# Source-score picks spread four at a time, and the last gathered block moved behind the stage boundary, in a two-layer graph attention kernel

### Which function is being tuned?

```python
# two rounds of: x += GAT(layernorm(x), src, dst); x += MoE_FFN(layernorm(x))
# N = 3750 nodes, 60000 edges sorted by dst, 512 features, 8 heads of 64
z = einsum('ni,hoi->nho', h, Wfc)
s_src, s_dst = einsum('nho,ho->nh', z, a_src), einsum('nho,ho->nh', z, a_dst)
e = leaky_relu(s_src[src] + s_dst[dst])           # one score for each edge and head
# layer 1 only: e = e * (1 + et_emb[edge_type]) * edge_weight
ex = exp(e - segment_max(e, dst)[dst])
alpha = ex / segment_sum(ex, dst)[dst]
out = segment_sum(alpha[:, :, None] * z[src], dst)
```

### Which lines change?

The 48 pair steps are ordered block by block (six blocks of 512 columns, eight steps each) in place of two phases over all chunks. The masked results of four steps are kept (`z` grows from 2 to 4 slots), and one spread round handles the four: four f32 matmuls with 32 output rows each, into four different 32-row parts of one bank, in place of four matmuls with 128 output rows. The source lists are laid out in that order, loaded in 24 units of two steps into three slots. Only two blocks are gathered in `front`; the 32 indirect DMAs of the third are issued by GpSimd in the softmax, and TensorE turns that block there, ahead of projection unit 18 (layer 0) or 4 (layer 1). VectorE waits for it before it adds the two scores. The layernorm statistics run two batches ahead instead of one, and ScalarE takes their roots earlier. The destination turns are moved to other steps.

```diff
-PHASES = 2
 WIDE_PICK = 2 * GE
-PB = NB_PE * GE // (PHASES * WIDE_PICK)
-SR = PB * WIDE_PICK
-PAIRS = PHASES * CH // 2 * PB
-ROUNDS = PHASES * CH // 2
+SUMS = NB_PE * GE // WIDE_PICK
+SPREADS = 4
+PAIRS = SUMS * CH // 2
+UNIT = 2
+ROW_UNITS = PAIRS // UNIT
+UW = UNIT * WIDE_PICK
+SRC_PER = 2 * PAIRS * WIDE_PICK // P
...
+ROOT_AT = (3, 1, 1, 1, 1)
...
-ROW_SLOTS = 2
-TURNS_AT = {**{15 + 2 * n: ("d", n) for n in range(GC - 3)}, 39: ("d", 12), 41: ("d", 13), 49: ("d", 14), 26: ("g", 0), 38: ("g", 1), 48: ("g", 2)}
+ROW_SLOTS = 3
+TURNS_AT = {**{15 + 2 * n: ("d", n) for n in range(GC - 2)}, 30: ("g", 0), 43: ("d", 14), 46: ("g", 1), 47: ("d", 13)}
+LAST_TURN = 18, 4
...
-        z = sb("z", [P, 2, D], F32)
-        tail = early[:, 2 * SR:].bitcast(F32)
+        z = sb("z", [P, SPREADS, D], F32)
...
-        sums = [k.ps[n] for n in (7, 2, 3, 4, 1, 7)]
+        sums = lambda b: k.ps[(7, 2, 3)[b % 3]]
+        pair_sum, pair_half, pair_group = (lambda m: m // (2 * SPREADS)), (lambda m: m // SPREADS % 2), (lambda m: m % SPREADS)
+        sum_at = lambda b: max((b + 1) * 2 * SPREADS, MODS_AT[-1] + 2 if layer == 1 else 0)
...
+        def pick(pool, i):
+
+            for j in range(J):
+                for c in range(CH):
+                    n = (i * J + j) * CH + c
+                    pool.indirect_dma_start(picked(i, j, c * H, H), None, k.src_scores[:, :],
+                                            bass.IndirectOffsetOnAxis(k.src_chunks[:, n:n + 1], 0)).then_inc(gathered[i * J + j], 16)
...
-                keys, tiles = (a.rearrange("(c f) -> c f", c=CH) for a in (k.src_key, k.src_tile))
-
-                def load_keys(r):
-                    phase, q = r // (CH // 2), r % (CH // 2)
-                    if r >= ROW_SLOTS:
-                        sp.wait_ge(onehot_ready, (r - ROW_SLOTS + 1) * PB * QUARTERS)
+                keys, tiles = (a.rearrange("(u a n) -> u a n", u=ROW_UNITS, a=2) for a in (k.src_key, k.src_tile))
+
+                def load_keys(u):
+                    if u >= ROW_SLOTS:
+                        sp.wait_ge(onehot_ready, (u - ROW_SLOTS + 1) * UNIT * QUARTERS)
+                    sp.dma_start(key_rows[u % ROW_SLOTS], keys[u].partition_broadcast(P)).then_inc(keys_loaded[u % ROW_SLOTS], 16)
+
+                def load_tiles(u):
+                    if u >= ROW_SLOTS:
+                        sp.wait_ge(mask_done, (u - ROW_SLOTS + 1) * UNIT)
                     for a in range(2):
-                        sp.dma_start(key_rows[r % ROW_SLOTS][:, a, :], keys[2 * q + a, phase * SR:(phase + 1) * SR].partition_broadcast(P)).then_inc(keys_loaded[r % ROW_SLOTS], 16)
-
-                def load_tiles(r):
-                    phase, q = r // (CH // 2), r % (CH // 2)
-                    if r >= ROW_SLOTS:
-                        sp.wait_ge(mask_done, (r - ROW_SLOTS + 1) * PB)
-                    for a in range(2):
-                        sp.dma_start(tile_rows[r % ROW_SLOTS][a * QT * H:(a + 1) * QT * H, :],
-                                     tiles[2 * q + a, phase * SR:(phase + 1) * SR].partition_broadcast(QT * H)).then_inc(tiles_loaded[r % ROW_SLOTS], 16)
+                        sp.dma_start(tile_rows[u % ROW_SLOTS][a * QT * H:(a + 1) * QT * H, :],
+                                     tiles[u, a].partition_broadcast(QT * H)).then_inc(tiles_loaded[u % ROW_SLOTS], 16)
...
+                for i in range(GS - 1):
+                    pick(pool, i)
...
-                    if b + 1 < NT // SBT:
-                        stats(b + 1)
+                    if b == 0:
+                        stats(1)
+                    elif b + 2 < NT // SBT:
+                        stats(b + 2)
                     norm(b, range(HNS, SBT))
+                    if b == 0:
+                        stats(2)
...
                 for m in range(PAIRS + 1):
                     between(m)
                     if m < PAIRS:
-                        r, b = m // PB, m % PB
-                        if b == 0:
-                            dve.wait_ge(keys_loaded[r % ROW_SLOTS], r // ROW_SLOTS * 32 + 32)
+                        u, at = m // UNIT, m % UNIT * WIDE_PICK
+                        if at == 0:
+                            dve.wait_ge(keys_loaded[u % ROW_SLOTS], u // ROW_SLOTS * 16 + 16)
                         for q in range(QUARTERS):
                             i = m * QUARTERS + q
                             if i >= OH:
                                 dve.wait_ge(selected, i - OH + 1)
-                            v.tensor_scalar(onehot[:, i % OH, :, :], key_rows[r % ROW_SLOTS][:, :, b * WIDE_PICK:(b + 1) * WIDE_PICK],
+                            v.tensor_scalar(onehot[:, i % OH, :, :], key_rows[u % ROW_SLOTS][:, :, at:at + WIDE_PICK],
                                             k.lanes[:, q:q + 1], None, ALU.is_equal).then_inc(onehot_ready, 1)
                     if m >= 1:
-                        r, b, u = (m - 1) // PB, (m - 1) % PB, (m - 1) % 2
-                        if b == 0:
-                            dve.wait_ge(tiles_loaded[r % ROW_SLOTS], r // ROW_SLOTS * 32 + 32)
-                        if m >= 3:
-                            dve.wait_ge(block_done, m - 2)
+                        n = m - 1
+                        u, at = n // UNIT, n % UNIT * WIDE_PICK
+                        if at == 0:
+                            dve.wait_ge(tiles_loaded[u % ROW_SLOTS], u // ROW_SLOTS * 32 + 32)
+                        if n >= SPREADS and pair_group(n) == 0:
+                            dve.wait_ge(block_done, n // SPREADS)
                         dve.wait_ge(selected, m * QUARTERS)
-                        v.scalar_tensor_tensor(masked[:, u, :], tile_rows[r % ROW_SLOTS][:, b * WIDE_PICK:(b + 1) * WIDE_PICK],
-                                               k.row_tile[:, 0:1], k.ps[5 + u][:, :], ALU.is_equal, ALU.mult).then_inc(mask_done, 1)
+                        v.scalar_tensor_tensor(masked[:, pair_group(n), :], tile_rows[u % ROW_SLOTS][:, at:at + WIDE_PICK],
+                                               k.row_tile[:, 0:1], k.ps[5 + n % 2][:, :], ALU.is_equal, ALU.mult).then_inc(mask_done, 1)
...
-                for m in range(max(turns_at) + 1):
+                def spread_round(r):
+
+                    b, half = r // 2, r % 2
+                    pe.wait_ge(mask_done, (r + 1) * SPREADS)
+                    if half == 0 and b >= 3:
+                        pe.wait_ge(sums_taken, b - 2)
+                    at = P - 2 * H - half * 2 * H
+                    for g in range(SPREADS):
+                        mm = nc.tensor.matmul(sums(b)[g * 4 * H:(g + 1) * 4 * H, :], k.spread[:, at:at + 4 * H], masked[:, g, :],
+                                              start=(half == 0), stop=(half == 1))
+                    mm.then_inc(block_done, 1)
+
+                for m in range(PAIRS + 1):
                     if m < PAIRS:
                         if m >= 2:
                             pe.wait_ge(mask_done, m - 1)
@@ -800,24 +825,16 @@
                                     mm = nc.tensor.matmul(k.ps[5 + m % 2][a * QT * H:(a + 1) * QT * H, :], parts[:, part, q, :], onehot[:, i % OH, a, :],
                                                           start=(q == 0 and part == 0), stop=(q == QUARTERS - 1 and part == 2))
                             mm.then_inc(selected, 1)
+                    if m >= 1 and pair_group(m) == 0:
+                        spread_round(m // SPREADS - 1)
                     side_work(m)
                     if m in turns_at:
                         turn_block(turn_order.index(turns_at[m]))
-                    if 1 <= m <= PAIRS:
-                        r, b = (m - 1) // PB, (m - 1) % PB
-                        phase, q = r // (CH // 2), r % (CH // 2)
-                        pe.wait_ge(mask_done, m)
-                        if phase == 1 and q == 0:
-                            if b == 0:
-                                if layer == 1:
-                                    pe.wait_ge(mod_read, MP)
-                                else:
-                                    pe.wait_ge(columns_taken, J)
-                            if b == PB - 1:
-                                pe.wait_ge(sums_taken, 1)
-                        at = P - 2 * H - q * 2 * H
-                        nc.tensor.matmul(sums[phase * PB + b], k.spread[:, at:at + P], masked[:, (m - 1) % 2, :],
-                                         start=(q == 0), stop=(q == CH // 2 - 1)).then_inc(block_done, 1)
+
+                if layer == 1:
+                    pe.wait_ge(mod_read, MP)
+                else:
+                    pe.wait_ge(columns_taken, J)
...
-                    if n % SBT == SBT - 1 and n // SBT + 1 < NT // SBT:
+                    if n % SBT == ROOT_AT[n // SBT] and n // SBT + 1 < NT // SBT:
...
-                def take_sums(phase):
-                    for b in range(PB):
-                        act.wait_ge(block_done, ((phase + 1) * (CH // 2) - 1) * PB + b + 1)
```

(150 more changed lines are left out.)

### Where does the old version spend its time?

The page is one execution under the profiler, slowest core; times in us unless marked ns, Lnnn a source line. Parts: engine busy times, 40 slices in busy tenths (PEclk is TensorE's granted clock), DMA queues, the critical chain, the costliest instruction groups (busy, mean ns, idle before and its releaser), DMA issues. The chain is left out here.

```text
span 3261.8 us, 39513 instructions
## 1 busy us (share of the span) xinstructions
PE 2817.2 (86%) x10116; PEld 1346.0 (41%) x10117; DVE 1961.3 (60%) x3419; ACT 659.8 (20%) x1097; POOL 1586.9 (49%) x1507
## 2 busy tenths in 40 slices
PE   6999888888887882699999699998888888666998
PEld 4444323222223552455554344443232222465665
DVE  6777866666665876623331356697666666765554
ACT  2001300000005651111111110032111111441333
POOL 4673177777770000244443047306777777203665
PEclk9999999999998885799999799999999999757999
DMA  7474477777771222256555548446777777455776
GB/s 264 99 124 144 146 208 209 209 208 209 209 208 60 78 78 78 62 132 149 152 146 127 160 131 159 96 142 195 210 211 210 211 211 211 144 212 123 123 128 106
DMA packets 341377, 512.24 MB, mean 157 GB/s; under 512 B 174186, under 2 KB 179546, under 8 KB 340582
## 3 DMA queue, kind: packets, MB, share of 16 engines
q0 software_dynamic: 115872, 317.04, 38.3%
q1 hardware_dynamic: 95926, 186.02, 16.8%
q10 hardware_dynamic: 129424, 7.21, 2.6%
HBM read 423.42 MB, written 86.70 MB: 156 GB/s over the span
## 5 line engine op out<-in xcount | busy, mean ns | idle before, releaser
L1192 POOL DMA_INDIRECT zg<-z_rows,src_groups x940 | 893.7, 951 | 424.7 <-issue 276.6
L1271 PE MATMUL bank<-zg,aggregate_onehot 128*128 x1888 | 941.8, 627 | 121.8 <-DVE zg L1239 113.3
L1239 DVE TENSOR_TENSOR zg<-zg,bank 128x1024 f32<-128x1024 f32 x470 | 573.7, 1221 | 425.9 <-DMA zg<-z_rows,src_groups 425.2
L1271 PEld LDWEIGHTS bank<-zg,aggregate_onehot 128*128 128x128 f32 x1888 | 307.8, 189 | 754.1 <-issue 747.5
L800 PE MATMUL bank<-alpha,front_table 128*64 128x512 bf16 x2304 | 270.6, 385 | 9.4 <-DVE alpha L666 9.4
L1174 ACT ACTIVATE acc<-bank 128x512 f32<-128x512 f32 x60 | 35.8, 597 | 1080.7 <-PE bank L1271 1080.7
L452 POOL DMA_INDIRECT front_d<-src_scores,src_chunks x192 | 204.2, 1064 | 58.5 <-issue 58.5
L2090 PE MATMUL bank<-exp_w,exp_h_t 128*117 128x512 f32 x512 | 225.7, 595 | 0.7 <-ACT exp_h_t L2037 0.7
L344 PE MATMUL bank<-zg,x 128*128 128x512 f32 x480 | 216.2, 606 | 5.3 <-PEq L360 4.7
L1944 POOL DMA_INDIRECT x_rows<-exp_y,exp_add_tok x64 | 136.4, 2131 | 159.0 <-DVE exp_y L1997 137.8
L2082 PE MATMUL bank<-exp_xg_t,exp_w 128*128 128x468 f32 x512 | 206.0, 561 | 0.7 <-ACT exp_xg_t L2026 0.7
(11 more groups left out here) (435 smaller groups left out, 3517.7 us busy)
## 6 DMA issues: line engine op xcount, KB each, us to landing
exp_w<-in_L_ffn_w SPq DMA_DIRECT2D x32, 1024.0 KB, 7.5
zg<-src_key SPq DMA_DIRECT2D x64, 384.0 KB
zg<-z_rows,src_groups POOLq DMA_INDIRECT x940, 3.7
zg<-src_tile SPq DMA_DIRECT2D x64, 192.0 KB, 3.7
exp_w<-in_L_ffn_W SPq DMA_DIRECT2D x2, 4096.0 KB, 17.8
x_rows<-x SPq DMA_DIRECT2D x10, 768.0 KB, 3.6
hn_rows<-zg SPq DMA_DIRECT2D x10, 768.0 KB, 3.5
x<-x_rows SPq DMA_DIRECT2D x5, 1536.0 KB, 13.5
```

Source lines behind the costliest of these rows:

```text
L1192: pool.indirect_dma_start(zg[:, r, j, :], None, k.z_rows[:, :], bass.IndirectOffsetOnAxis(k.src_groups[:, n:n + 1], 0)).then_inc(gathered[ ...
L1239: v.tensor_tensor(z, z, bcast_last(scales[:, at:at + J * H], DH), ALU.mult).then_inc(msg_ready, 1)
L1271: mm = nc.tensor.matmul(k.banks[:, bass.ds(bank, 1), :].rearrange("p a n -> p (a n)"), onehot_at(n)[:, j, :], zg[:, bass.ds(at, 1), j, :]. ...
```

### How fast was the old version?

| what | value |
|---|---|
| time, median of 3 runs | 3252.19 us (3250.85 to 3254.24) |
| profiled execution: its time, its span | 3263.52 us, 3261.8 us |
| TensorE, VectorE, GpSimd, ScalarE busy | 86%, 60%, 49%, 20% of the span |
| L800, the pick matmuls, both layers | 270.6 us busy, 2304 matmuls |
| L666, one-hots on VectorE | 384 of 488 ns |
| L675, masks on VectorE | 96 of 745 ns |
| L452, gathered picks on GpSimd | 204.2 us busy, 192 indirect DMAs |
| pick loop of layer 0, by the timeline | from 95.8 us to about 288 us |
| pick loop of layer 1, by the timeline | from about 1912 us to about 2108 us |

### Faster or slower?

The edit cost 0.93% of the run time.

The changed kernel takes 3287.51 us (median of 4 runs, 3280.8 to 3296.66) against 3253.22 us for the kernel before in the same comparison. The ratio is 1.0093 with a 95% interval of 1.0075 to 1.0111: slower by 0.9%, some 30 us by this estimate and 34.3 us by the two medians.

What follows compares the result with a forecast made beforehand. The prediction took TensorE to bound the pick loop. Its terms, a gain of 5 us in layer 0, a loss of 2 in layer 1 and 4 off for statistics, gave -7 us: 3245 us, range 3215 to 3260.

Steps and rivals of the forecast that it cites:

- cheaper spreads in the pick loops: Pick loops: 36 of 48 spreads vanish per layer, 38 us; 34 us kept in layer 0, 38 in layer 1.
- a gather behind the stage boundary: Softmax: the last 32 indirect DMAs delay layer 0's add by 29 us and cost layer 1 40 us.
- the boundary holds GpSimd: End of the front stage: GpSimd is held like the other engines, so its last 32 indirect DMAs start only afterwards.
- the other way that it named: Stage boundary: if GpSimd could run its picks before it, both loop gains stay whole, ending near 3185 us.
- what four spreads at once save in a steady step: Pick loop on TensorE: a round of four narrow spreads costs what one spread costs, 1.06 us.
- the length of the wait: Softmax start: 32 DMAs take 41 us, about 44 with landing, turn and copy; layer 1's handoff stands about 49 after it.
- what the loops give: Pick loops: 34 us saved in layer 0 and 38 us in layer 1.
- VectorE's bounds: Layer 0 pick loop: VectorE also makes the bounds and stalls TensorE for some 5 us.
- the statistics: Before the pick loops: earlier layernorm statistics take some 2 us off each layer.
- The stated way to the slower side: Pick loops: VectorE, stalled by bounds and later masks, limits shrinking to 28 us each; 44 us stay; near 3262 us.

### Why was the prediction wrong?

The prediction was 3245 us, a gain of 7 us, and the kernel became about 34 us slower at the median (3287.51 against 3253.22). The two mechanisms that it set against each other, cheaper spreads in the pick loops and a gather behind the stage boundary, both acted; the sizes of both were wrong, in the same direction.

**The main cause.** The 32 indirect DMAs of the last gathered block, moved behind the all-engine boundary that ends the front stage, hold up the softmax. GpSimd stood idle for 31.5 us ahead of the boundary in layer 0 and 44.9 us in layer 1, and issued them only afterwards. VectorE's add of the two scores moved from 14.8 to 55.5 us behind the boundary in layer 0, and from 15.0 to 62.4 in layer 1. With these DMAs alone put back in front of the boundary the kernel took 3235.37 us, a ratio of 0.9932 (0.9908 to 0.9956) to the kernel before (3259.6 us in that comparison), where the full change has 1.0093 (1.0075 to 1.0111).

**Right: the boundary holds GpSimd.** The prediction read this from one row, in which GpSimd's first gather behind another boundary had idled 48.39 us until that boundary opened. Here GpSimd idled 31.5 and 44.9 us in the same way, so the other way that it named, in which GpSimd makes these picks before the boundary and both loops keep their gain, did not come about. Its figure for that, 3185 us, does not follow from its own terms either: 34, 38 and 4 us off give 3176. And picks made ahead of the boundary have a cost that it did not name. With the 32 DMAs put back into the front stage, which took 3235.37 us, GpSimd ended last in layer 0: its last DMA ended at 276.4 us, the boundary opened at 284.9, and the add stood at 304.9 us beside 305.1 in the kernel before. Only layer 1 kept its gain.

**Right: what four spreads at once save in a steady step.** It said that one round of four narrow spread matmuls costs what one wide spread costs, 1.06 us, so four steps save 3.2 us. Measured: a round of eight records takes 1.06 us, and four steps with one transpose of a block take 11.96 us where four steps without one took 15.08. No run changed the spreads alone; this is read from the traces. The Trainium skill, in "TensorEngine Tiling (Array Packing)", section "Key Properties", says that different tiles can load weights and multiply in parallel; the trace agrees, with 1.06 us for eight records of 32 output rows, as one full-width spread took.

**Wrong: the length of the wait.** The prediction put 44 us from the boundary to the gathered block turned and copied, at 1.27 us a DMA, and in layer 1 49 us to the handoff, the small matmuls behind VectorE's first scan; the block was copied and the add began 55.5 us behind the boundary in layer 0, and layer 1's handoff came after 56.6. The step that failed is the pace: it took GpSimd's pace from stretches in which VectorE ran other work. In the changed kernel the first DMA stands beside the 8.15 us scan and takes 8.88 us, and in layer 0 the third stands beside VectorE's next pass, of 4.22 us, and takes 4.57. That is 7.9 + 3.6 = 11.5 us more in layer 0, where the add came 40.7 us late in place of 29, and 7.9 us in layer 1, where it was 47.4 in place of 40. With the scan made to wait until the gather had ended, every one of the 32 DMAs took 0.94 to 0.96 us in both layers, and the 32 took 40.0 us in layer 0, so VectorE's operations beside them are the cause. The Trainium skill, in "SBUF — State Buffer", section "SBUF: two separate sides", describes a port pair that VectorE and GpSimd share as an exclusive lock, held for a whole instruction while the other blocks; among VectorE's operations it counts those with two SBUF inputs, against a GpSimd operation that reads SBUF. The trace agrees in its times, since the scan has two such inputs, the 8.88 us DMA ended 0.8 us after the scan did (270.6 and 269.9 us), and the scan itself kept its 8.15 us. That this lock is the reason no run here shows.

**Wrong: what the loops give.** The prediction took 34 and 38 us off the two pick loops; they gave 26.0 and 29.2. In layer 1 it applied the saving to all 48 steps. Eight of them run in a chain in which VectorE waits for the matmul of the edge-type factors (2.1 to 2.2 us in each); they take 5.10 us each before and after, and the stretch over them went from 41.35 to 42.65 us in place of 6.4 us less. In layer 0 it gave VectorE's bounds as the reason for a loss of 5 us; over the last 28 steps, where most of the bounds are made, the loop lost only 2.3 of the 22.4 us hoped for. The larger loss is one that it did not name: the faster loop reached the first transposes of the destination scores before their data, with waits of 3.74 us for the loads and 3.26 us for ScalarE's copy, and the four steps there took 23.94 us in place of 17.20. This is read from the trace; no run moved these transposes.

**Not shown: the statistics.** It counted 2 us a layer for the earlier layernorm statistics. Alone in the kernel before they left its one run at 3259.93 us beside a median of 3259.6, and the first pick matmul at 96.1 us beside 95.8, at a lower granted clock (0.89 against 0.93 over the first 95 us).

**The sum.** With the measured sizes layer 0 comes to -26.0 + 40.7 = +14.7 us, where the prediction had -5, and layer 1 to -29.2 + 47.4 = +18.2, where it had +2. Of these 36 us some 19 are the longer wait and 17 the smaller gain of the loops. The first picks came 3.0 and 2.8 us earlier in the profiled execution, from a cause that is open, which leaves about 27 us of the 34 between the medians. The stated way to the slower side, 3262 us, held loops that shrink by at most 28 us each against an unchanged 44 us wait; it had the loops about right and missed that the wait could grow as well. What stays open is the scatter, 3280.8 to 3296.66 us for the same kernel: the two profiled executions are only 17.3 us apart, because a stretch of layer 0 that the change does not touch took 9.5 us less in the changed kernel's.

### What carries over to other kernels?

Work moved behind a stage boundary is priced from the boundary on, by its whole serial length on its engine, even where that engine sits idle ahead of it: 32 cheap DMAs cost 41 and 47 us, and the same DMAs in front of the boundary turned a loss of 0.9% into a gain of 0.7%. Left in front, they have a price as well, as soon as the loop beside them is made shorter than that engine's own work: the gain then came from the layer in which GpSimd's last DMA ended ahead of the loop (2075.0 us against 2079.2). When two engines are brought side by side that had not run together, take their pace from a stretch with that very neighbour, or leave room for the neighbour's longest instruction. A saving in each step of a loop holds only for steps that the shortened engine bounds: count the steps in which another chain sets the pace, and ask which input the faster loop will reach too early.

### What did the runs show of the hardware?

- GpSimd's indirect DMA takes 0.95 us by itself, 8.88 us beside an 8.15 us VectorE scan, and 4.57 us beside a 4.22 us pass with two large SBUF operands. VectorE's scan and pass kept their 8.15 and 4.22 us. Beside the pick loop's VectorE work the same DMAs took 0.94 to 3.02 us in the kernel before, most of them under 1.3.
- With GpSimd's indirect DMAs last ahead of a boundary, the boundary opened 8.5 and 8.2 us after the last one ended; with GpSimd idle for 31.5 us before it, it opened 0.3 us after the last engine. What fills the 8 us is open. In the kernel before, 10.1 us lay between the last DMA's end and the boundary in layer 0 (280.1 to 290.2), so by an estimate from these numbers GpSimd was only about 1.6 us from setting that boundary too.
- Over TensorE's idle stretch of 37 us the mean granted clock was 0.53, and 0.50 (1.2 GHz) in 20 us of it; behind it 30 records took 15.73 us. Over an idle of 21 us the mean was 0.55, and 20 records behind it took 11.20 us, where they take 8.82 at a granted clock of 1.00 (2.4 GHz). In layer 0 of the changed kernel this cost nothing: from the add to the first eviction it was 112.5 us against 112.4.
